# Attention scores: maxima one step later, spreading ahead of turning, and the tail's masks on GpSimd

### What does this kernel compute?

```python
xl = (x @ Wl).reshape(n, H, D)
xr = (x @ Wr).reshape(n, H, D)
msg = xl[src] + xr[dst]
act = jnp.where(msg > 0, msg, NEG_SLOPE * msg)
e = jnp.einsum('ehd,hd->eh', act, att)
m = jax.ops.segment_max(e, dst, num_segments=n)
p = jnp.exp(e - m[dst])
denom = jax.ops.segment_sum(p, dst, num_segments=n)
alpha = p / (denom[dst] + 1e-16)
out = jax.ops.segment_sum(alpha[..., None] * xl[src], dst, num_segments=n)
```

### Which lines change?

VectorE takes the maxima of quad s - 2 in step s, not of quad s - 1, and makes its masks for quad s + 6 there, only while there are batches. TensorE spreads quad s - 1 first in step s and turns batch s behind it. ScalarE starts copying the maxima out one batch later. From quad 31 on (`LATE`) GpSimd makes the masks, behind its last gather, as 0 and -1, and TensorE lays them with an identity times 2^100. The lines on the new semaphore's count at the start are shown too.

```diff
--- before.py
+++ after.py
@@ -671,6 +671,7 @@
         head_rows = sb("head_rows", [P, HEADS, P])
         head_ones = sb("head_ones", [P, HEADS, P], BF16)
         identb = sb("identb", [P, P], BF16)
+        ident_big = sb("ident_big", [P, P], BF16)
 
         wide = [ps(f"wide{i}", [P, 2, HEADS, P]) for i in range(2)]
         scoreT_ps = ps("scoreT_ps", [P, BATCH, P])
@@ -690,6 +691,7 @@
         scoreT_tp = done("scoreT_tp")
         scoreT_done = done("scoreT_done")
         away_done = done("away_done")
+        away_late = done("away_late")
         wide_done = done("wide_done")
         topped = done("topped")
         scanned = done("scanned", per=HEADS)
@@ -698,6 +700,11 @@
         ctx.callback(stage.clear)
         block = ctx.enter_context(nc.Block())
         LOADS = 4 * 16
+        LATE = BATCHES + RA - 2
+
+        def masked(q):
+
+            return (away_done.sem, away_done.after(q)) if q < LATE else (away_late.sem, away_late.after(q - LATE))
 
         @block.sync
         def _(sp):
@@ -708,7 +715,7 @@
 
             def row(q):
                 if q >= RP:
-                    sp.wait_ge(away_done.sem, away_done.after(q - RP))
+                    sp.wait_ge(*masked(q - RP))
                 sp.dma_start(prow[:, q % RP, :], pointers_dram[q * QUAD * P:(q + 1) * QUAD * P, 0].partition_broadcast(P)).then_inc(
                     prow_in[q % RP], 16)
 
@@ -729,12 +736,13 @@
             one = pool.to_reg(1.0)
             nc.gpsimd.memset(env.part[:, ITEMS_U - 1:BATCHES * BATCH, :], 0.0).then_inc(made, 1)
             nc.gpsimd.tensor_copy(identb[:], env.ident[:]).then_inc(made, 1)
+            nc.gpsimd.tensor_scalar(ident_big[:], env.ident[:], BIG, None, ALU.mult).then_inc(made, 1)
             nc.gpsimd.memset(head_rows[:], 0.0).then_inc(made, 1)
-            pool.wait_ge(made, 3)
+            pool.wait_ge(made, 4)
             for n in range(PIECES):
                 nc.gpsimd.affine_select(out=head_rows[:], in_=head_rows[:], compare_op=ALU.not_equal, fill=one, base=-n * HEADS,
                                         pattern=[[-1, HEADS], [0, P]], channel_multiplier=1).then_inc(made, 1)
-                pool.wait_ge(made, 4 + n)
+                pool.wait_ge(made, 5 + n)
             nc.gpsimd.tensor_copy(head_ones[:], head_rows[:]).then_inc(made, 1)
             pool.wait_ge(tables_in, LOADS)
             for i in range(ITEMS_U):
@@ -745,6 +753,11 @@
                                         in_offset=bass.IndirectOffsetOnAxis(ap=env.packed[:, i, 0:1], axis=0)).then_inc(xl_in[u], 16)
                 pool.indirect_dma_start(out=xr[:, u, :], out_offset=None, in_=xr_dram,
                                         in_offset=bass.IndirectOffsetOnAxis(ap=env.packed[:, i, 1:2], axis=0)).then_inc(xr_in[u], 16)
+            for q in range(LATE, QUADS):
+                pool.wait_ge(wide_done.sem, wide_done.after((q - RA) * 2 + 1))
+                pool.wait_ge(prow_in[q % RP], q // RP * 16 + 16)
+                nc.gpsimd.tensor_scalar(away[:, q % RA].rearrange("p u e -> p (u e)"), prow[:, q % RP, :].bitcast(F32), env.iota_col[:, 0:1],
+                                        1.0, ALU.is_equal, ALU.subtract).then_inc(away_late.sem, 1)
 
         @block.tensor
         def _(pe):
@@ -761,13 +774,13 @@
                 _, item = nc.values_load_multi_w_load_instructions(
                     env.pairs[0:1, q, 0, :], [mybir.EngineType.PE], min_val=0, max_val=ITEMS_U - 1,
                     skip_runtime_bounds_check_because="place_edges numbers items from counts that sum to EDGES")
-                pe.wait_ge(away_done.sem, away_done.after(q))
+                pe.wait_ge(*masked(q))
                 pe.wait_ge(scoreT_done.sem, scoreT_done.after(min(q, BATCHES - 1)))
                 for u in range(QUAD):
                     d, v = u // 2, u % 2
                     if v == 0 and q:
                         pe.wait_ge(topped.sem, topped.after(q * 2 + d - 2))
-                    nc.tensor.matmul(wide[d][:, v], identb[:], away[:, q % RA, u, :].unsqueeze(1).broadcast_to([P, HEADS, P]),
+                    nc.tensor.matmul(wide[d][:, v], identb[:] if q < LATE else ident_big[:], away[:, q % RA, u, :].unsqueeze(1).broadcast_to([P, HEADS, P]),
                                      start=True, stop=True)
                     for h in range(HEADS):
                         mm = nc.tensor.matmul(wide[d][:, v, h, :], head_ones[:, h, :],
@@ -777,15 +790,16 @@
                         mm.then_inc(wide_done.sem, 1)
 
             pe.wait_ge(tables_in, LOADS)
-            pe.wait_ge(made, 4 + PIECES)
+            pe.wait_ge(made, 5 + PIECES)
             for a in range(2):
                 mm = nc.tensor.matmul(turn_ps[:, a * HALF:(a + 1) * HALF], rows_k[:, a, :].bitcast(F32), env.ident[0:HALF, 0:HALF],
                                       start=True, stop=True)
             mm.then_inc(turned, 1)
-            for q in range(QUADS):
-                if q < BATCHES:
-                    turn(q)
-                widen(q)
+            for s in range(QUADS + 1):
+                if s:
+                    widen(s - 1)
+                if s < BATCHES:
+                    turn(s)
 
         @block.scalar
         def _(act):
@@ -810,10 +824,10 @@
                                          ACT.Copy).then_inc(spread_done.sem, 1)
 
             for b in range(BATCHES):
-                if b > CHUNKS[0][1]:
-                    spread(b - CHUNKS[0][1] - 1)
+                if b > CHUNKS[0][1] + 1:
+                    spread(b - CHUNKS[0][1] - 2)
                 copy(b)
-            for q in range(BATCHES - CHUNKS[0][1] - 1, QUADS):
+            for q in range(BATCHES - CHUNKS[0][1] - 2, QUADS):
                 spread(q)
             act.wait_ge(shrink_done, 1)
             nc.scalar.activation(env.shrink[:], env.shrink[:], ACT.Exp)
@@ -886,18 +900,18 @@
             chain.link(v.tensor_tensor(gate[:, 1:PAIRS], tile_f[:, 1:PAIRS], tile_f[:, 0:PAIRS - 1], ALU.not_equal))
             chain.link(v.tensor_scalar(gate[:], gate[:], -BIG, None, ALU.mult))
             chain.link(v.memset(largest[:], -BIG))
-            for q in range(RA - 1):
+            for q in range(RA - 2):
                 keep_away(q)
             dve.wait_ge(turned, 1)
             chain.link(v.tensor_copy(env.pointers[:].bitcast(F32), turn_ps[:, 0:PAIRS]))
             dve.wait_ge(made, 1)
-            for s in range(QUADS + 1):
+            for s in range(QUADS + 2):
                 if s < BATCHES:
                     add_up(s)
-                if s:
-                    tops(s - 1)
-                if s + RA - 1 < QUADS:
-                    keep_away(s + RA - 1)
+                if s >= 2:
+                    tops(s - 2)
+                if s < BATCHES:
+                    keep_away(s + RA - 2)
                 if s < BATCHES:
                     score(s)
             dve.wait_ge(spread_done.sem, PAIRS)
```

### What does the profiler show before the change?

One profiled execution on the slowest core, in us unless ns is written; L12 is line 12 of the kernel. 1 busy time (PEld: TensorE's weight loads), 2 busy tenths in 40 slices (PEclk: granted clock), 3 DMA queues, 4 the chain that ended last, 5 costly groups with the idle time before them and its releaser, 6 DMA issues. The chain is left out here.

```text
span 3559.0 us, 58437 instructions
## 1 busy us (share of the span) xinstructions
PE 2906.3 (82%) x17260; PEld 2426.5 (68%) x17260; DVE 2133.7 (60%) x3866; ACT 1752.3 (49%) x3559; POOL 1460.0 (41%) x1529
## 2 busy tenths in 40 slices
PE   0899982336573999999999978976987895999998
PEld 0799971224353899999999955745655674888887
DVE  7566666778452555555556423742662475777777
ACT  0556640012151444444444445744755673777777
POOL 0677407770181222222222274356347332333332
PEclk9999995557696999999999999999999997999999
DMA  0555534341563333333333232443343343444443
GB/s 7 162 157 157 152 122 136 116 115 42 158 184 108 116 118 118 118 118 119 120 118 118 83 107 88 142 123 102 112 141 106 97 142 118 148 153 149 149 153 137
DMA packets 245997, 438.68 MB, mean 123 GB/s; under 512 B 36572, under 2 KB 165382, under 8 KB 245846
## 3 DMA queue, kind: packets, MB, share of 16 engines
q1 hardware_dynamic: 158966, 288.02, 25.2%
q0 software_dynamic: 29920, 64.64, 6.8%
q10 hardware_dynamic: 56960, 84.07, 6.5%
HBM read 279.34 MB, written 157.06 MB: 123 GB/s over the span
## 5 line engine op out<-in xcount | busy, mean ns | idle before, releaser
L1218 POOL TENSOR_TENSOR mid_x_buf<-mid_x_buf,mid_bd_b 128x256 f32<-128x256 f32 x320 | 238.3, 782 | 655.3 <-ACT mid_xn L1345 655.3
L1980 POOL TENSOR_TENSOR post_x1o<-post_x1b,post_bb_b 128x1024 f32<-128x1024 f32 x80 | 192.4, 2405 | 379.2 <-DMA post_x1b<-x1b_rows 379.2
L1583 PE MATMUL sum_bank<-sum_h_src,sum_sel_l 128*128 x1056 | 265.0, 395 | 94.2 <-SPq L1552 61.4
L1563 POOL DMA_INDIRECT sum_h_src<-h_rows,packed x294 | 283.9, 966 | 89.5 <-issue 83.5
L1800 POOL TENSOR_TENSOR layer_z<-layer_z,weights_nb_b 128x256 f32<-128x256 f32 x240 | 171.7, 748 | 340.0 <-DVE layer_z L1844 340.0
L1583 PEld LDWEIGHTS sum_bank<-sum_h_src,sum_sel_l 128*128 128x128 f32 x1056 | 191.3, 191 | 169.2 <-issue 147.7
L1612 DVE TENSOR_TENSOR sum_sel_l<-iota_row,pointers 128x512 f32<-128x512 f32 x132 | 91.0, 693 | 287.5 <-PE sum_bank L1583 276.3
L1474 DVE TENSOR_TENSOR mid_hidT_lo<-mid_hid,mid_hidT_hi 128x256 fp32r<-128x256 f32 x160 | 89.2, 557 | 246.3 <-ACT mid_hidT_hi L1360 246.3
L1710 PE MATMUL layer_a_ps<-layer_zT,weights_wa 128*128 128x512 f32 x480 | 218.3, 598 | 1.3 <-DVE layer_aT_lo L1814 1.3
L577 DVE TENSOR_TENSOR pre_xT_lo<-pre_xT_ps,pre_xT_hi 128x1024 fp32r<-128x1024 f32 x80 | 98.0, 1224 | 162.6 <-ACT pre_xT_hi L512 162.6
L1163 PE MATMUL mid_w_ps<-mid_xnT_hi,mid_w_hi 128*128 128x256 f32 x1280 | 182.6, 285 | 1.3 <-DVE mid_xnT_lo L1438 0.9
(11 more groups left out here) (276 smaller groups left out, 8068.4 us busy)
## 6 DMA issues: line engine op xcount, KB each, us to landing
x1b_rows<-mid_x_buf ACTq DMA_DIRECT2D x80, 512.0 KB, 3.4
post_x1b<-x1b_rows SPq DMA_DIRECT2D x80, 512.0 KB, 3.4
pre_x_buf<-in_x_dram SPq DMA_DIRECT2D x79, 512.0 KB, 3.7
mid_x_buf<-in_x_dram SPq DMA_DIRECT2D x79, 512.0 KB, 3.9
out_dram<-post_x1o SPq DMA_DIRECT2D x78, 512.0 KB, 2.6
layer_h_row<-h_rows SPq DMA_DIRECT2D x60, 512.0 KB, 4.4
h_rows<-rows SPq DMA_DIRECT2D x60, 512.0 KB
scores_prow<-pair_pointers SPq DMA_DIRECT2D x44, 256.0 KB, 3.3
```

The source lines that it names most:

```text
L1218: ins = nc.gpsimd.tensor_tensor(x_buf[:, s, n:n + HID], x_buf[:, s, n:n + HID], bd2_b[:, n:n + HID], ALU.add)
L1563: pool.indirect_dma_start(out=h_src[:, i, :], out_offset=None, in_=h_dram, in_offset=bass.IndirectOffsetOnAxis(ap=env.packed[:, i, 0:1], a ...
L1583: nc.tensor.matmul(bank[:, bass.ds(tile & (BANKS - 1), 1), 0:HID], sel[:, k // QUAD % R, u, :], h_src[:, bass.ds(item, 1), :], start=False ...
L1980: nc.gpsimd.tensor_tensor(x1o[:, r, :], x1b[:, u % RB, :], bb_b[:], ALU.add).then_inc(x1o_done.sem, 1)
```

### How long did it take before?

| | value |
|---|---|
| median of 3 runs | 3558.21 us (3555.6 to 3561.41) |
| profiled execution's own time | 3560.74 us |
| its span in the trace | 3559.0 us |
| mean granted TensorE clock | 0.925 |
| busy share PE / DVE / ACT / POOL | 82% / 60% / 49% / 41% |
| first `scores` add on VectorE starts | 548.5 us |
| last turning matmul starts | 833.7 us |
| last maxima of a half quad start | 889.1 us |

### What was predicted before the run?

The prediction took GpSimd's gathers to bound the changed scores loop: 22 steps save 12.3 us, the last step 2.3 us, the tail's masks 2.7 us; 3558.2 - 17.3 = 3541 us, range 3530 to 3551 us.

### Did it help?

Faster: a run takes 0.9% less time than it did.

The changed kernel takes 3526.38 us (3524.91 to 3529.95) against 3557.43 us before, a ratio of 0.991 with a 95% interval of 0.9897 to 0.9922: 31.0 us less (the two profiled executions differ by 33.9 us). I had forecast 3541 us with 3530 us as the lower end, so the direction was right and the gain came out almost twice as large.

What follows compares the result with a forecast made beforehand.

Steps and rivals of the forecast that it cites:

- VectorE's wait for the spreading goes: Scores stage, before VectorE's reductions: the wait for TensorE's spreading, 53.3 us in all, 2.2 us a step, should go.
- GpSimd becomes the bound: Scores stage: VectorE alone would need about 9.1 us a step, but GpSimd's eight gathers a batch take 10.0 us.
- The step of 10.8 us, in bounds of 10.4 to 10.95 us: Scores stage: step set by GpSimd's gathers, likeliest 10.8 us; 22 steps save 22 x 0.56 = 12.3 us.
- The last step saves 2.3 us: Last step between adds, its batch of two items only: falls to VectorE's 9.1 us and saves 2.3 us.
- nothing for the quad: Tail: one more quad is left for it, but fills the wait for the last scores, so counted as nothing.
- The tail's masks save 2.7 us: Tail: idle GpSimd takes the twelve masks VectorE made there, 12 x 0.22 = 2.7 us saved.
- The way to a slower kernel: Scores stage: two gathers a batch last 1.9 us, step 11.9 us, about 3565 us; slower by over 0.2%: chance 0.04.

### Why the forecast had the direction and missed the size

The main cause of the 31 us is that the score stage's loop lost VectorE's wait for TensorE and came down from 11.35 us a step to 10.26 us, where GpSimd's gathers bound it. A step adds and scores a batch of four items, whose rows GpSimd fetches by eight gathers, and takes the maxima of one quad. TensorE turns a batch's scores and spreads a quad's masks and scores over the nodes, and the maxima are taken of what was spread; the tail is what follows the last batch. Putting only the maxima a step later, with every mask of the tail left on VectorE, gave the same loop (10.23 us a step) and 3531.4 us against 3560.3 us for the kernel before on the same chip. The forecast was 3541 us, 3530 to 3551 us; 3526.4 us was measured. Point by point:

- **VectorE's wait for the spreading goes: right.** It was 53.3 us before the reductions in the loop, and is 0.0 us in the changed trace. The source of TensorE's loop looks turned round, but the stream of TensorE's instructions is the same in both kernels apart from the identity in the tail (turn 0, widen 0, turn 1, widen 1, ...). What moves is VectorE's place for the maxima, one step later.
- **GpSimd becomes the bound: right.** With the second of an item's two gathers left out for every other item, so that scores are made from old rows, the changed kernel fell by a further 28 us, to 3498.5 us, with steps of 8.92 us, VectorE's own length. The same gathers left out of the kernel before moved it by nothing measurable (ratio 0.9996, 0.9986 to 1.0005).
- **The step of 10.8 us, in bounds of 10.4 to 10.95 us: wrong, and this is the step that failed.** It measured 10.26 us, below the lower bound, and 22 steps brought 23.9 us instead of 12.3 us. I took the eight gathers (10.0 us) and added 0.4 us (the average over the trace of before) to 0.95 us (one held gather in every batch), as if the hold belonged to the gathers. It belongs to the places of two engines' instructions. Before, from the eleventh batch on, GpSimd was released by the end of VectorE's add of the gathered rows, and in 11 of 14 batches the fifth gather then started 0.14 us into the pass of 1.22 us in which VectorE applies the leaky slope, and lasted 1.90 us. The average mixed these batches with six earlier ones in which GpSimd ran without a wait, at 10.07 us each. In the changed loop GpSimd runs without a break and VectorE starts when the last gather lands; a gather starts 0.19 us ahead of the pass and the next as it ends, and only 1 of 178 lasts over 1.5 us where 13 of 177 did. What is left of the hold is small: 0.15 us a batch by VectorE's mask and 0.08 us by the end of the add. Nothing in the change aimed at this place; that it came out well was luck. Moving VectorE's mask behind the scores, which starts the pass 0.4 us sooner and changes no work, brought 1.83 us gathers back: steps of 10.97 us and 3540.1 us, close to what I had forecast for the change itself. Making the mask twice, which starts the pass 0.4 us later, gave 10.58 us.
- **The last step saves 2.3 us: right in size (2.5 us), but one was left out.** The way from the last add to the last turning holds maxima too, and fell from 12.5 to 9.0 us. That is 3.5 us that my sum did not have; it counted the 24 steps between the adds and not the one behind the last add. Of it, 2.4 us are once more the wait for the spreading, and about 1 us are VectorE's four scans over the maxima of the first 24 quads (0.96 us), which moved behind the last scores. One more quad of maxima and these scans are now left for the tail. I had counted nothing for the quad, since it fills the wait for the last spreading: VectorE's wait there fell from 3.3 us to 0.5 us, and with the masks still on VectorE the tail took 55.8 us against 55.4 us before, so almost nothing was given back.
- **The tail's masks save 2.7 us: near.** The tail took 52.6 us instead of 55.4 us. With the tail's masks alone put on GpSimd it took 53.1 us in the trace, and the timed runs could not tell it from before; with them put back on VectorE it took 55.8 us. I had given GpSimd's masks no price: they take 2.0 us each, four times VectorE's 0.48 us, and fit into a quad of 2.46 us by 0.4 us only.

The missing 11.6 us of the loop and 3.5 us of its end are the 15 us between forecast and result. The way to a slower kernel that I had named, two held gathers a batch instead of one, was the same mechanism with the opposite sign; that the place could also turn out better than before was not weighed, though the six batches at 10.07 us stood in the trace of before. How far the new places could have been foreseen is open: a gather's landing after its start spreads by 0.25 us in the changed trace alone (2.6 to 2.8 us for the last of a batch), and moving a pass by 0.4 us was worth 0.3 to 0.7 us a step.

The Trainium skill, in "SBUF — State Buffer", section "SBUF: two separate sides", describes an exclusive lock on a pair of ports that VectorE and GpSimd share: a VectorE instruction in a 2-port perf mode, or one with two SBUF inputs against a GpSimd instruction that reads SBUF, and a GpSimd instruction exclude each other, and the one that starts first has the pair for its whole length. It adds that GpSimd cannot write the descriptors of its DMAs while VectorE runs a 2-port perf-mode instruction. The trace agrees in kind: a gather that starts inside such a pass is held to about the pass's end, and one that starts ahead of it is not held by it (the 1.1 us gather of the changed loop starts 0.20 us into the mask and is held by that). The other way round it agrees in part: a cast of VectorE that starts 0.58 us into a gather is held until about the gather's end, but the pass of the leaky slope that starts 0.19 us after a gather takes 1.22 us, no more than elsewhere. Which port or lock holds the gathers no run here shows; the runs show the places and the lengths.

### What carries over to other kernels?

When one engine stops waiting and another becomes the bound, price the new bound from stretches in which it already ran free, and not from an average that mixes them with stretches in which it waited (here 10.07 us a batch against 10.4 us), and treat holds between engines as a matter of place, to be worked out anew for the new order, with both signs in the range. Where GpSimd gathers bound a loop, look at which VectorE pass starts just ahead of a gather: here moving a 0.48 us mask from one side of the scores to the other was worth 13 us. And count the steps at both ends of a pipeline: the one behind the last add brought as much as three in the middle.

### What did the runs show of the hardware?

Over the traces of all eight kernels (116 such gathers), a gather that starts x us into VectorE's `scalar_tensor_tensor` over 128x1024 f32 lasts 0.95 + (1.09 - x) us: 1.90 us at 0.14, 1.83 us at 0.21, 1.53 us at 0.51, 1.22 us at 0.82, and 0.95 us from 1.09 us on. The add of the two gathered tiles holds it in the same way (1.99 us at 0.05, 1.65 us at 0.40, 1.04 us at 1.01; the eight that started in its first 0.04 us were not held), and so does the mask of 128x512, f32 to bf16, with its shorter length (1.10 us at 0.20). Of over 400 gathers that started inside the reductions over PSUM or SBUF and the small casts, one lasted 1.02 us, and a mask began during it; no other lasted over 0.97 us. Of the product with the attention vector nothing can be said: no gather started in its first 1.08 us. That the hold ends 0.1 us ahead of the end of the pass's row, and that it depends on the start alone, I had not expected.

It goes the other way too. VectorE's second cast of a step (128x16, f32 to bf16) takes 0.17 us where it starts 0.45 to 0.49 us into a gather, and 0.36 to 0.38 us, to about the gather's end, where it starts 0.57 to 0.59 us into one (98 casts in the eight traces, one of them only 0.28 us). From the kernel before, GpSimd's gathers and then VectorE's casts, at 602 us and at 706 us:

```profile
601.80 0.95 POOL L746 DMA_INDIRECT scores_xr<-xr_rows,packed  x1 [0.30 <-issue]
...
705.47 0.95 POOL L744 DMA_INDIRECT part<-xl_rows,packed  x1 [0.30 <-issue]
```

```profile
602.27 0.17 DVE L858 CAST scores_parts<-scores_rest 128x16 bf16<-128x16 f32 x1
...
706.05 0.36 DVE L858 CAST scores_parts<-scores_rest 128x16 bf16<-128x16 f32 x1
```

This happened in 14 steps of the loop before, most of which took 11.53 us instead of 11.34 us, and in 2 of the loop after: some 2.3 us of the 23.9 us that the loop gave.

A mask of 128x512 from f32 to bf16 with two operations takes 2.0 us on GpSimd and 0.48 us on VectorE.
